# Half-layer norm, groups of two row tiles and new planned durations in a four-layer graph network

## The diff under test

The mean and variance, the reciprocal root and the shift work on one half of a layer (four tiles) at a time, each half with its own waits; the store has one semaphore for each half. Values and quotients go in four groups of two tiles instead of three groups of three, three and two. In the planning, most step durations are set anew, the latency after ScalarE, VectorE and GpSimd steps is set to 0.15 us, and copying values out may again fall to ScalarE or VectorE, for 0.36 and 0.34 us. Of the durations a part is shown.

```diff
-        stored = [sem(f"stored{k}") for k in SLOTS] * PAIRS
+        stored = [[sem(f"stored{k}_{h}") for h in range(H)] for k in SLOTS] * PAIRS
...
-        GROUPS = [range(3 * g, min(3 * g + 3, T)) for g in range((T + 2) // 3)]
+        GROUPS = [range(t, t + 2) for t in range(0, T, 2)]
...
-            "stats": {"DVE": 0.85}, "mean_var": {"DVE": 0.65}, "rstd": {"POOL": 1.95}, "shift": {"DVE": 0.17},
-            "h_nat": {"ACT": 0.8, "DVE": 0.5}, "turn": {"PE": 0.44}, "hT": {"ACT": 0.58, "DVE": 0.68},
...
-            "vals": {"PE": 0.67}, "vals_out": {"DVE": 0.56}, "s1": {"DVE": 0.27}, "own": {"PE": 0.9}, "own_out": {"ACT": 0.58, "DVE": 0.68},
...
-            "pturn": {"PE": 0.44}, "keep": {"ACT": 0.58, "DVE": 0.65}, "weigh": {"PE": 0.9}, "mixed": {"DVE": 0.75},
-            "elu": {"ACT": 0.63}, "x": {"DVE": 1.42},
...
-            "gate": {"PE": 1.05}, "gate_out": {"ACT": 0.69}, "r_n": {"DVE": 0.7}, "n_sum": {"DVE": 0.7}, "n": {"ACT": 0.72},
...
+            "stats": {"DVE": 0.8}, "mean_var": {"DVE": 0.33}, "rstd": {"POOL": 2.0}, "shift": {"DVE": 0.2},
+            "h_nat": {"ACT": 0.8, "DVE": 0.55}, "turn": {"PE": 0.44}, "hT": {"ACT": 0.5, "DVE": 0.6},
...
+            "vals": {"PE": 0.45}, "vals_out": {"ACT": 0.36, "DVE": 0.34}, "s1": {"DVE": 0.42}, "own": {"PE": 0.9}, "own_out": {"ACT": 0.52, "DVE": 0.6},
...
+            "pturn": {"PE": 0.44}, "keep": {"ACT": 0.5, "DVE": 0.61}, "weigh": {"PE": 0.9}, "mixed": {"DVE": 0.6},
+            "elu": {"ACT": 0.54}, "x": {"DVE": 1.33},
...
+            "gate": {"PE": 1.4}, "gate_out": {"ACT": 0.64}, "r_n": {"DVE": 0.65}, "n_sum": {"DVE": 0.61}, "n": {"ACT": 0.68},
...
-        LATENCY = {"PE": 0.25, "ACT": 0.08, "DVE": 0.08, "POOL": 0.1, "SP": 0.1}
+        LATENCY = {"PE": 0.25, "ACT": 0.15, "DVE": 0.15, "POOL": 0.15, "SP": 0.1}
...
-                step("mean_var", k, L, after=[("stats", k, L, h) for h in range(H)])
-                step("rstd", k, L, after=[("mean_var", k, L)])
-                step("shift", k, L, after=[("rstd", k, L)])
-                for t in range(0, T, 2):
-                    step("h_nat", k, L, t, after=[("shift", k, L)] + [before("store", kp, h) for h in range(H) if L == "att0"])
+                    step("mean_var", k, L, h, after=[("stats", k, L, h)])
+                    step("rstd", k, L, h, after=[("mean_var", k, L, h)])
+                    step("shift", k, L, h, after=[("rstd", k, L, h)])
+                    for t in range(h * TH, (h + 1) * TH, 2):
+                        step("h_nat", k, L, t, after=[("shift", k, L, h)] + ([before("store", kp, h)] if L == "att0" else []))
...
-                    step("weigh", k, L, t, h, after=[("keep", k, L, t, h), ("s1", k, L), last], takes=("bank", (k, L, "acc", t // 3), 1), until=[("mixed", k, L, t // 3)])
+                    step("weigh", k, L, t, h, after=[("keep", k, L, t, h), ("s1", k, L), last], takes=("bank", (k, L, "acc", t // 2), 1), until=[("mixed", k, L, t // 2)])
...
-                if name[0] == "vals_out" and name[2] != "att3":
-                    return {"ACT": 0.48, "DVE": 0.56}
+                if name[0] == "vals_out" and name[2] == "att3":
+                    return {"DVE": 0.34}
...
+        def tiles_of(ap, h):
+            return ap[:, h * TH:(h + 1) * TH]
+
...
-            return bank_of(k, L, "acc", t // 3)[:, t % 3 * VW:(t % 3 + 1) * VW]
+            return bank_of(k, L, "acc", t // 2)[:, t % 2 * VW:(t % 2 + 1) * VW]
...
-                if t % 3 == 0 and h == 0:
-                    take(k, L, "acc", t // 3)
+                if t % 2 == 0 and h == 0:
+                    take(k, L, "acc", t // 2)
...
-                    m = pe.matmul(acc(k, L, t), tile_of(turned_of(k, L, t), i), vals[k][:, i, :], start=t % 3 == 0 and i == 0, stop=i == T - 1, skip_group_check=True)
+                    m = pe.matmul(acc(k, L, t), tile_of(turned_of(k, L, t), i), vals[k][:, i, :], start=t % 2 == 0 and i == 0, stop=i == T - 1, skip_group_check=True)
...
-                if h == H - 1 and t == GROUPS[t // 3][-1]:
-                    read_by(k, L, "acc", t // 3, last=("mixed", k, L, t // 3))
+                if h == H - 1 and t == GROUPS[t // 2][-1]:
+                    read_by(k, L, "acc", t // 2, last=("mixed", k, L, t // 2))
...
-                if t0 == first_pair("ACT", k, L):
-                    act.wait_ge(*made("shift", k, L))
-                    if L == "att0" and k >= 2:
-                        act.wait_ge(stored[k], 16 * H * (k // 2))
+                act.wait_ge(*made("shift", k, L, t0 // TH))
+                if L == "att0" and k >= 2:
+                    act.wait_ge(stored[k][t0 // TH], 16 * (k // 2))
...
-            def do_mean_var(k, L):
-                for h in range(H):
-                    dve.wait_ge(*made("stats", k, L, h))
-                for t in range(T):
+            def do_mean_var(k, L, h):
+                dve.wait_ge(*made("stats", k, L, h))
+                for t in range(h * TH, (h + 1) * TH):
...
-                m.then_inc(*signal("mean_var", k, L))
-
-            def do_shift(k, L):
-                dve.wait_ge(*made("rstd", k, L))
-                dve.scalar_tensor_tensor(shift[k][:], mean_var[k][:, :, 0], -1.0, rstd[k][:], ALU.mult, ALU.mult).then_inc(*signal("shift", k, L))
+                m.then_inc(*signal("mean_var", k, L, h))
+
+            def do_shift(k, L, h):
+                dve.wait_ge(*made("rstd", k, L, h))
+                dve.scalar_tensor_tensor(tiles_of(shift[k], h), mean_var[k][:, h * TH:(h + 1) * TH, 0], -1.0, tiles_of(rstd[k], h),
+                                         ALU.mult, ALU.mult).then_inc(*signal("shift", k, L, h))
...
-                if t0 == first_pair("DVE", k, L):
-                    dve.wait_ge(*made("shift", k, L))
-                    if L == "att0" and k >= 2:
-                        dve.wait_ge(stored[k], 16 * H * (k // 2))
+                dve.wait_ge(*made("shift", k, L, t0 // TH))
+                if L == "att0" and k >= 2:
+                    dve.wait_ge(stored[k][t0 // TH], 16 * (k // 2))
...
-            def do_rstd(k, L):
-                pool.wait_ge(*made("mean_var", k, L))
-                pool.tensor_scalar(rstd[k][:], mean_var[k][:, :, 1], EPS, 1.0, ALU.add, ALU.mult).then_inc(*pool_s.done("var", k, L))
+            def do_rstd(k, L, h):
+                r = tiles_of(rstd[k], h)
+                pool.wait_ge(*made("mean_var", k, L, h))
+                pool.tensor_scalar(r, mean_var[k][:, h * TH:(h + 1) * TH, 1], EPS, 1.0, ALU.add, ALU.mult).then_inc(*pool_s.done("var", k, L, h))
...
-                pool.tensor_tensor(rstd[k][:], rstd[k][:], minus_half[:], ALU.pow).then_inc(*signal("rstd", k, L))
+                pool.tensor_tensor(r, r, tiles_of(minus_half, h), ALU.pow).then_inc(*signal("rstd", k, L, h))
...
-                sp.dma_start(graph_of(out, k)[:, tiles, :], h_nat[k][:, tiles, :]).then_inc(stored[k], 16)
+                sp.dma_start(graph_of(out, k)[:, tiles, :], h_nat[k][:, tiles, :]).then_inc(stored[k][h], 16)
```

More of the change, by code:

```diff
@@ L192, in build @@
         COST = {
-            "load_x": {"SP": 0.7}, "load_adj": {"SP": 4.0}, "store": {"SP": 0.7},
-            "mask": {"DVE": 0.7, "POOL": 3.7}, "edges": {"DVE": 0.7, "POOL": 3.7},
-            "stats": {"DVE": 0.85}, "mean_var": {"DVE": 0.65}, "rstd": {"POOL": 1.95}, "shift": {"DVE": 0.17},
-            "h_nat": {"ACT": 0.8, "DVE": 0.5}, "turn": {"PE": 0.44}, "hT": {"ACT": 0.58, "DVE": 0.68},
-            "hT_split": {"DVE": 1.1}, "nat_split": {"DVE": 1.1}, "q": {"PE": 0.7}, "q_hi": {"ACT": 0.68}, "q_lo": {"DVE": 0.75},
@@ L198, in build @@
-            "vals": {"PE": 0.67}, "vals_out": {"DVE": 0.56}, "s1": {"DVE": 0.27}, "own": {"PE": 0.9}, "own_out": {"ACT": 0.58, "DVE": 0.68},
-            "s2": {"PE": 1.75}, "logits": {"PE": 1.4}, "best": {"DVE": 1.26}, "less": {"DVE": 0.38}, "leaky": {"ACT": 1.15}, "probs": {"ACT": 1.15},
-            "pturn": {"PE": 0.44}, "keep": {"ACT": 0.58, "DVE": 0.65}, "weigh": {"PE": 0.9}, "mixed": {"DVE": 0.75},
-            "elu": {"ACT": 0.63}, "x": {"DVE": 1.42},
-            "gather": {"PE": 0.93}, "sum_hi": {"ACT": 0.59, "DVE": 0.68}, "sum_lo": {"DVE": 0.68},
@@ L203, in build @@
-            "gate": {"PE": 1.05}, "gate_out": {"ACT": 0.69}, "r_n": {"DVE": 0.7}, "n_sum": {"DVE": 0.7}, "n": {"ACT": 0.72},
-            "h_less_n": {"DVE": 0.7}, "z_part": {"DVE": 0.7}, "state": {"DVE": 0.7}, "state_hi": {"ACT": 0.63, "DVE": 0.43},
-            "state_lo": {"DVE": 0.7, "POOL": 1.33}, "back": {"PE": 0.44}, "nat_hi": {"ACT": 0.59, "DVE": 0.68}, "nat_lo": {"DVE": 0.7},
-            "x_gru": {"DVE": 0.7}}
+            "load_x": {"SP": 0.5}, "load_adj": {"SP": 4.5}, "store": {"SP": 0.5},
@@ new lines, in build @@
+            "mask": {"DVE": 0.62, "POOL": 3.7}, "edges": {"DVE": 0.62, "POOL": 3.7},
+            "stats": {"DVE": 0.8}, "mean_var": {"DVE": 0.33}, "rstd": {"POOL": 2.0}, "shift": {"DVE": 0.2},
+            "h_nat": {"ACT": 0.8, "DVE": 0.55}, "turn": {"PE": 0.44}, "hT": {"ACT": 0.5, "DVE": 0.6},
```

(17 more changed lines are left out.)

## The program it belongs to

```python
h = relu(layernorm(x));  x = x + L0(h)   # logits = h a12 h' terms, leaky, mask, softmax, elu(h W1 + (att h) W2)
h = relu(layernorm(x));  x = x + L1(h)   # 3 x: m = h w[i]; aggr = A' m; h = gru_cell(aggr, h)
h = relu(layernorm(x));  x = x + L2(h)   # e = s1 + s2, mask, softmax, elu(att (h W))
h = relu(layernorm(x));  x = x + L3(h)   # e = leaky(s1 + s2), mask, softmax, elu(att (h W + b))

def _layernorm(x, axis=-1, eps=1e-05):
    m = jnp.mean(x, axis=axis, keepdims=True)
    v = jnp.var(x, axis=axis, keepdims=True)
    return (x - m) / jnp.sqrt(v + eps)
```

## Baseline

| what | value |
| --- | --- |
| median of 3 runs | 1357.48 us |
| profiled execution, own time | 1354.85 us |
| span of the profile | 1353.1 us |
| mean granted TensorE clock | 0.957 |
| TensorE matmul busy | 1196.3 us (88%), 7732 instructions |
| VectorE busy | 1021.2 us (75%), 2583 instructions |
| ScalarE busy | 792.3 us (59%), 1104 instructions |
| GpSimd busy | 318.7 us (24%), 148 instructions |

### Its profile

How to read it: one execution, slowest core, us unless ns; L and a number is a source line. 1 busy time by engine, 2 the same in 40 slices (tenths; PEclk the granted TensorE clock), 3 DMA queues, 4 the chain that set the end, 5 groups by cost and what they waited for, 6 DMA issues and landing times. The chain is left out here.

```text
span 1353.1 us, 22489 instructions
## 1 busy us (share of the span) xinstructions
PE 1196.3 (88%) x7732; PEld 1053.3 (78%) x7732; DVE 1021.2 (75%) x2583; ACT 792.3 (59%) x1104; POOL 318.7 (24%) x148
## 2 busy tenths in 40 slices
PE   2899989898998979999999888999999897978677
PEld 1788877787778869988778777998778797956467
DVE  4985677877678899777678799876777798654666
ACT  0666565574456767775456667765456677733346
POOL 5920012601011188000110189200110072001000
PEclk9899989998999989999999898999999998989788
DMA  8100300100320010000203010000030000000000
GB/s 270 43 1 1 125 1 1 32 1 1 124 97 29 1 32 16 17 1 1 95 30 126 1 32 16 18 1 1 6 120 1 1 9 25 17 0 1 1 1 16
DMA packets 30222, 44.51 MB, mean 33 GB/s; under 512 B 3360, under 2 KB 21920, under 8 KB 30112
## 3 DMA queue, kind: packets, MB, share of 16 engines
q1 hardware_dynamic: 27984, 42.54, 8.8%
q10 hardware_dynamic: 2128, 0.53, 0.2%
HBM read 38.87 MB, written 4.19 MB: 32 GB/s over the span
## 5 line engine op out<-in xcount | busy, mean ns | idle before, releaser
L599 PE MATMUL psum<-vals,turned 128*128 128x129 f32 x3072 | 407.2, 278 | 8.0 <-DVE turned L897 6.0
L599 PEld LDWEIGHTS psum<-vals,turned 128*128 128x128 f32 x3072 | 380.3, 194 | 17.4 <-DVE turned L897 7.9
L588 PE MATMUL psum<-ident,scores 128*128 128x128 f32 x1536 | 234.3, 286 | 58.3 <-ACT scores L701 51.9
L879 DVE CUSTOM_DVE_ANT_0 scores<-psum,mask 128x1024 f32<-128x1024 f32 x192 | 233.7, 1219 | 40.4 <-PE psum L588 18.6
L588 PEld LDWEIGHTS psum<-ident,scores 128*128 128x128 f32 x1536 | 190.8, 148 | 70.9 <-ACT scores L701 46.5
L701 ACT ACTIVATE scores<-scores,shift_by 128x1024 f32<-128x1024 f32 x192 | 216.5, 1143 | 32.9 <-DVE shift_by L889 25.8
L707 ACT ACTIVATE turned<-psum 128x512 f32<-128x512 f32 x248 | 144.7, 593 | 105.1 <-PE psum L588 103.7
L694 ACT ACTIVATE scores<-scores,s_col 128x1024 f32<-128x1024 f32 x128 | 146.2, 1146 | 66.7 <-DVE vals L865 31.7
L999 POOL TENSOR_SCALAR rstd<-mean_var 128x8 f32<-128x8 f32 x32 | 7.3, 228 | 666.0 <-DVE mean_var L812 624.7
L616 PE MATMUL psum<-edges,part_hi 128*128 128x512 f32 x384 | 154.6, 403 | 0.3 <-ACT extra L673 0.3
L616 PE MATMUL psum<-edges,part_lo 128*128 128x512 f32 x384 | 152.1, 396 | 0.0
(11 more groups left out here) (140 smaller groups left out, 2049.6 us busy)
## 6 DMA issues: line engine op xcount, KB each, us to landing
adj_in<-in_adj SPq DMA_DIRECT2D x32, 1024.0 KB, 9.1
xs<-in_x SPq DMA_DIRECT2D x16, 256.0 KB, 2.9
out_x<-h_nat SPq DMA_DIRECT2D x16, 256.0 KB, 2.8
raw_w_ih<-in_L_gnn_w_ih ACTq DMA_DIRECT2D x1, 192.0 KB, 4.5
raw_w_hh<-in_L_gnn_w_hh SPq DMA_DIRECT2D x1, 192.0 KB, 4.7
raw_weight<-in_L_gnn_weight SPq DMA_DIRECT2D x1, 192.0 KB, 5.0
raw_W<-in_L_gnn_W ACTq DMA_DIRECT2D x1, 64.0 KB, 2.9
raw_a<-in_L_gnn_a ACTq DMA_DIRECT2D x1, 64.0 KB, 3.3
```

What stands on the lines that cost most here:

```text
L588: m = pe.transpose(tile_of(to, i), tile_of(scores_of(k, L, t), h * TH + i), ident[:])
L599: m = pe.matmul(acc(k, L, t), tile_of(turned_of(k, L, t), i), vals[k][:, i, :], start=t % 3 == 0 and i == 0, stop=i == T - 1, skip_group_c ...
L879: dve.tensor_tensor_reduce(scores_of(k, L, t), logit.rearrange("p b n -> p (b n)"), mask[k][:, t, :], 1.0, LOWEST, ALU.add, ALU.max, top[k ...
```

## A guess before measuring

The prediction took TensorE to bound most of the kernel, and layer-start latency where the last graph runs alone. 12 us there plus 6 us elsewhere gave 1357.5 - 18 = 1339.5, about 1340 us, range 1320 to 1358.

## Timing with the edit

Change in run time: -1.7%.

The changed kernel takes 1333.78 us (median of 4 runs, 1331.88 to 1337.57) against 1356.97 us before (4 runs); the ratio is 0.9832, 95% interval 0.981 to 0.9855. That is 23.2 us less.

What follows compares the result with a forecast made beforehand.

Steps and rivals of the forecast that it cites:

- the lone tail: Stretch where the last graph runs alone, not bound by TensorE; three uncovered layer starts there were to give 12 us.
- the rest of the span: Everything outside the last graph's stretch alone; estimated to give another 6 us, since most starts there are covered.
- three uncovered starts in the lone tail at 4 us each, 12 us: Where the last graph runs alone, halves shorten three layer starts by some 4 us each, 12 us in all.
- the first half is far ahead of the second everywhere: At layer starts, the first half's norm, transposes and values run under the previous layer's last tiles; the second's chain stays serial.
- the 4 us forecast for each: Some 4 us saved at each layer start that no other graph's work covers.
- half the transposes and, by estimate, a third of 8.5 us: At an uncovered start, savings between first transpose and score column: 0.97 of 1.94 us transposes, a third of 8.5 us.
- x of the first half after tile 3 rather than tile 5: With halves, the first half's input at a layer start is ready two tiles earlier, so its norm starts under previous work.
- another 6 us inside the span: Estimated 6 us out of 51.9 and 38.8 us of TensorE waits, most starts there being covered by the other graph.
- no product came or went: On TensorE, the change removes no matrix product; small steps are added only on engines that are not the limit.
- Lone-tail growth: Rival: reordering lengthens the last graph's stretch alone by a layer leaving 18.9 us idle; about 1365 us, slower chance 0.16.

## Looking back

### Why the prediction came out right, and where its terms were off

The forecast was about 1340 us (1320 to 1358), faster by 18 us; the kernel took 1333.8 us, faster by 23.2 us. Direction and size held, but the two terms of the sum were both mis-sized, in opposite ways: the lone tail brought 3.1 us instead of 12, the rest of the span 18.3 us instead of 6. That their sum still came near the measured gain is luck.

**The main cause** is the half-layer norm, which took idle time from TensorE, with the order of work that the planner made around it. With the whole norm put back and all else as changed, the kernel took 1376.9 us instead of 1333.8 us. In four pairs of kernels that differ in the norm alone the half norm moved the time by -43.1, -30.1, -19.1 and +5.0 us, mean -21.8 us; by an estimate from the scatter of these four values the mean itself is uncertain by some 10 us. In the profiles of the four pairs TensorE's idle time fell each time, by 22.7, 24.6, 15.2 and 2.7 us, while the busy time of the same 7732 products moved by -16.8, -4.9, -6.7 and +8.0 us; the pair that lost time lost it there. Of the 21.4 us between the two profiled executions here, 19.1 us are idle time.

The waits that the half norm acts on directly are those for normalised rows. TensorE waited 24.2 to 36.4 us in all for them in the five half-norm kernels that were traced, and 37.3 to 54.0 us in the six whole-norm ones (the 54.0 us in the slowest of ten executions). The time did not follow these waits one to one: here they fell by 12.8 us, 8.0 of them in the lone tail, which became only 3.1 us shorter, and in the pair that lost 5.0 us they fell by 12.1 us.

How much the half norm brings in one given kernel did not hold: moving the head start of the even graphs in the planner from 130 to 131 took the whole-norm kernel from 1376.9 to 1338.7 us, and the half-norm kernel from 1333.8 to 1343.7 us. Under the old durations the half norm and groups of two together gained only 4.2 us (1352.4 against 1356.6 us). So the 23.2 us of this change cannot be split exactly between the norm and a good order, and that stays open.

**The other two parts.** The new durations alone took 1359.4 us against 1356.6 us before, so in that order they gain nothing by themselves; under the old durations the other two parts took 1352.4 us, so in that one order the durations were needed. Whether it was the durations or the order that they happened to give was not tried. With groups of three tiles put back, at the head start of 130, the kernel took 1329.2 us, 4.5 us less than with groups of two; one order cannot show that as a cost of the groups, since another order alone moved the changed kernel by 9.9 us.

**The step "three uncovered starts in the lone tail at 4 us each, 12 us"** was mis-sized: they gave 3.1 us (163.7 to 160.6 us from the end of the last graph's first layer on). By start:

- The gated unit's start and body, from the end of the first layer's weighted sums to the last transposes of the gated unit, went from 72.8 to 72.3 us. The first half's transposes ran ahead (at 1170.94 us), but only three products followed them. The second half's transposes came 7.6 us after the end of the first layer, where all eight had come after 7.7 us. Behind them the sums over neighbours began after 8.3 instead of 9.3 us, and half of this 1.0 us was lost again further on.
- The third layer, from there to the end of its weighted sums, went from 41.2 to 41.7 us. The forecast took it that the first half is far ahead of the second everywhere. After the gated unit it is not: the two halves' `x` come 1.5 us apart, and then the two halves stand in line. In the trace of the changed kernel (L1000 is the reciprocal root of a half, L533 its transposes, L550 its values):

```profile
1245.39 1.01 POOL L1000 TENSOR_TENSOR rstd<-rstd,minus_half 128x4 f32<-128x4 f32 x1
...
1246.76 1.08 POOL L1000 TENSOR_TENSOR rstd<-rstd,minus_half 128x4 f32<-128x4 f32 x1
...
1247.38 1.09 PE L533 MATMUL psum<-ident,h_nat 128*128 128x128 f32 x4 [4.02 <-DVE h_nat L823]
...
1249.25 2.06 PE L550 MATMUL psum<-w_vals,extra 128*128 128x129 f32 x8 [0.78 <-ACT extra L672]
...
1251.10 1.06 PE L533 MATMUL psum<-ident,h_nat 128*128 128x128 f32 x4
```

  The second half's transposes start 7.7 us after the end of the gated unit (1243.37), where all eight started after 6.3 us before the change.
- The last layer alone came near the 4 us forecast for each, with 3.0 us (49.6 to 46.6 us). Of these, 1.0 us came ahead of the transposes that TensorE waited for (7.49 to 6.51 us after the last sums), and 0.9 us between them and the score column (8.52 to 7.59 us), where the forecast had half the transposes and, by estimate, a third of 8.5 us. In the orders that were run it took groups of two for that: from the end of the gated unit on, half norm and groups of two take 87.7 to 88.4 us, half norm and groups of three 90.0 us, whole norm 90.4 to 91.0 us. The reason given, x of the first half after tile 3 rather than tile 5, held: at the last layer it was there 6.4 us ahead of the end of the previous layer's sums, and 1.9 us ahead before the change.

The forecast also left out what TensorE's clock takes back. Windows of the last layer's start in the changed kernel, the stretch before the idle time, the idle time, after it, and the score products alone (start and end, length, busy time of TensorE, of its weight loads, of VectorE, ScalarE and GpSimd, then the granted clock, DMA share and GB/s):

```profile
1280.00:1286.00 6.00, 6.00 (x54) 5.88 (x53) 2.22 (x9) 2.68 (x6) 1.20 (x2) 1.00 0.00 0
1286.00:1291.60 5.60, 0.12 (x2) 0.01 (x1) 3.91 (x15) 1.23 (x3) 1.20 (x2) 0.79 0.00 0
1291.60:1297.00 5.40, 5.38 (x16) 3.16 (x16) 0.75 (x1) 0.74 (x2) 0.00 (x0) 0.58 0.00 0
1292.60:1295.90 3.30, 3.30 (x5) 1.21 (x5) 0.00 (x0) 0.60 (x1) 0.00 (x0) 0.50 0.00 0
```

The score products in the kernel before:

```profile
1314.24:1316.20 1.96, 1.96 (x7) 1.00 (x7) 0.56 (x1) 0.00 (x0) 0.00 (x0) 0.94 0.00 0
```

The granted clock was 1.00 (2.4 GHz) while TensorE was busy, fell in 5.5 us of idle time, and stood at 0.58 on average in the 5.4 us behind it, most of it at the lower level of 1.2 GHz (0.50 from 1292.60 to 1295.90 us). Four transposes took 1.09 us there and 0.60 us ahead of it, and the four score products took 3.62 us, against 2.00 us in the kernel before, where the longer batch of transposes and values ran ahead of them. So these products took back 1.6 us of what the start gained. The Trainium skill, "TensorE: Matmul & The Clock Gate", section "Part 1: The HAM clock gate", names an idle state at 1.2 GHz and a busy state at 2.4 GHz; this trace agrees, with a granted clock of 1.00 ahead of the idle time and 0.50 behind it.

**The step "another 6 us inside the span"** was mis-sized the other way: 18.3 us went there. With two graphs in flight TensorE's waits for the exponentials fell from 41.5 to 19.5 us, while waits at the end of the gated steps grew from 6.3 to 17.6 us. The forecast treated most starts with two graphs as covered; before the change there were 41.5 us of such waits, in 8 stretches of up to 8.6 us, in which neither graph had the next product of TensorE's order ready. But 16.0 us of such waits in that stretch were reached with the whole norm too, in the kernel that took 1338.7 us, so this term is the order's as much as the norm's. The waits for normalised rows, which the norm acts on directly, fell by 4.9 us in that stretch, close to the 6 us.

**The steps that held**: no product came or went (7732 in both), and with 53 instructions more VectorE's busy time still fell from 1021.2 to 1010.9 us; GpSimd, with 66 more, was busy for 26% of the span. What they cost by themselves was not tried. Lone-tail growth, the way to about 1365 us, did not come in the changed kernel. (The forecast gave that way 18.9 us of idle time; added to its own 1339.5 us this makes 1358.4 us, and it does not say how it comes to 1365.) But a reordering as dear as that does exist: the kernel with the whole norm and all else as changed took 1376.9 us, by idle time and by 16.8 us of the same products at a granted clock of 0.947, not by a longer tail.

### What to carry to other kernels

Where a planner sets the order of many engines, one run of a change measures the change and one draw of an order: here kernels that differ by 1 in a planning number lay 10 and 38 us apart, while the kernel before did not move when that number changed by 2. Time such a change as a pair in several orders before believing its size, and read beside the time the bounding engine's idle time and the waits that the change acts on. Here both were lower in every pair, in the pair that lost time too, though neither gives the size of the gain.

Splitting a serial start in halves pays where the first half's input comes well ahead of the second's; where both come together the halves stand in line and the start is no shorter. It also takes work that can go on with one half: at the gated unit, where only three products could, the next work began 1.0 us sooner.

### What the runs showed of the hardware

The reciprocal root on GpSimd took 1.64 us on 128x8 and 1.01 us on 128x4 (medians), so two halves cost 0.38 us more than the whole, but a half comes 0.63 us sooner.

Busy time of the same 7732 products ranged from 1192.6 us (changed kernel at a head start of 128, granted clock 0.962) to 1210.8 us (whole norm at 130, 0.947). So kernels with the same products differ not only in the idle time of TensorE but also in how long its products take: between the changed kernel and the same with the whole norm 16.8 of 39.5 us were products that took longer. The two do not simply follow each other: the kernel with half norm and groups of three had the least idle time, 128.2 us, and 1199.7 us of busy time at 0.959. What in an order sets the clock was not tried.
